# One 128x8 power for two norms of neighbouring groups in the third edge stage of a graph-network kernel

## What was changed

The two powers of a step become one of 128x8 values: row 0 holds the squares of the first norm of group g, row 1 the variance of the second norm of group g-1. DVE writes both rows into one tile (`vv[0]`), and a single count (`rs1`) stands for both results, with one more power of 128x4 at the end for the last group. `s2_ends` keeps its place at the head of the DVE step and waits for the joint power.

```diff
+            def s2_power(g, u, use):
+                apart(pool, *s2["mv1"](g + 1))
+                if isinstance(g, int) and g == 0:
+                    pool.tensor_tensor(rstd[0][u][:, 0, :], vv[0][u][:, 0, :], neg_half[:, 0:G], ALU.pow).then_inc(s2["rs1"].sem, 1)
+                else:
+                    apart(pool, *s2["var2"](g))
+                    pool.tensor_tensor(rstd[0][u][:, :, :], vv[0][u][:, :, :],
+                                       neg_half[:, :].rearrange("p (a b) -> p a b", a=2), ALU.pow).then_inc(s2["rs1"].sem, 1)
+
+            def s2_last_power(g, u, use):
+                if isinstance(g, int) and g == EDGE_GROUPS - 1:
+                    pool.wait_ge(*s2["var2"](g + 1))
+                    pool.tensor_tensor(rstd[0][1 - u][:, 1, :], vv[0][1 - u][:, 1, :], neg_half[:, 0:G], ALU.pow).then_inc(s2["rs1"].sem, 1)
+
             def s2_step(at):
-                at(4, power(1, s2, 2, of_variance, s2["var2"]))
-                at(3, power(0, s2, 1, of_squares, s2["mv1"]))
+                at(3, s2_power)
+                at(4, s2_last_power)
                 at(-1, gather_src(2, x2_table, seg[2]["agg"]))
...
+            def s2_squares(g, u, use):
+                dve.wait_ge(*s2["sq2"](g + 1))
+                dve.tensor_reduce(vv[0][u][:, 0, :], square2[u][:, :, :], mybir.AxisListType.X, ALU.add).then_inc(s2["mv1"].sem, 1)
+
             def s2_variance(g, u, use):
                 dve.wait_ge(*s2["mv2"](g + 1))
-                dve.tensor_scalar(vv[1][u][:, 0, :], mv[1][u][:, :, 1], LN_EPS / 4.0, None, ALU.add).then_inc(s2["var2"].sem, 1)
+                dve.tensor_scalar(vv[0][1 - u][:, 1, :], mv[1][u][:, :, 1], LN_EPS / 4.0, None, ALU.add).then_inc(s2["var2"].sem, 1)
 
             def s2_ends(g, u, use):
 
-                dve.wait_ge(*s2["rs2"](g + 1))
+                dve.wait_ge(*s2["rs1"](g + 2))
                 reuse(dve, s2["x"], g)
-                dve.tensor_tensor(root_end[u][:, :], rstd[1][u][:, 0, :], is_end[:, tiles_of(g)], ALU.mult).then_inc(s2["ends"].sem, 1)
+                dve.tensor_tensor(root_end[u][:, :], rstd[0][1 - u][:, 1, :], is_end[:, tiles_of(g)], ALU.mult).then_inc(s2["ends"].sem, 1)
...
-                at(3, sum_of_squares(0, square2, s2, 1, s2["sq2"]))
+                at(3, s2_squares)
```

More of the change, by code:

```diff
@@ L436, in build @@
         s1d = signals_by_buffer("w_in*16 x_in*16 x_st*16", E)
-        s2 = signals("tr xt l_mm r_mm gelu rows_mm fg_mm sq2 mv1 rs1 xb y st2 mv2 var2 rs2 ends=trs shift x", E)
+        s2 = signals("tr xt l_mm r_mm gelu rows_mm fg_mm sq2 mv1 xb y st2 mv2 var2 ends=trs shift x", E)
+        s2.update(signals("rs1", E + 1))
         s2d = signals_by_buffer("x_in*16 x_st*16", E)
```

## The computation

```python
def _L2_gnn_ref(x, edge_index, W_l, b_l, W_r, gamma, beta):
    agg = jax.ops.segment_sum(x[src], dst, num_segments=n)
    cnt = jax.ops.segment_sum(jnp.ones_like(src, dtype=x.dtype), dst, num_segments=n)
    mean = agg / jnp.maximum(cnt, 1.0)[:, None]
    f = mean @ W_l + b_l + x @ W_r
    f = jax.nn.gelu(f, approximate=False)
    f = _layer_norm(f, gamma, beta)
    return f + x

x = _layernorm(x + _L2_gnn_ref(x, edge_index, ...), axis=-1)
```

## The kernel as it stood

| what | value |
|---|---|
| median of 3 runs | 3187.17 us (3186.9 to 3188.09) |
| the profiled execution: its own time, its span | 3189.27 us, 3187.5 us |
| PE, DVE, ACT, POOL busy, whole span | 82%, 75%, 49%, 77% |
| stretch of 2150 to 2470 us (inside the third edge stage): POOL busy | 260.35 of 320 us |
| the same stretch: DVE, PE, ACT busy | 235.10, 243.34, 154.20 us |
| the same stretch: granted TensorE clock | 0.98 |
| the same stretch: idle of DVE ahead of `s2_y`, on POOL's power | 38.0 us, 45 times |
| the same stretch: idle of DVE ahead of `s2_ends`, on POOL's power | 33.5 us, 45 times |

### Profiler output for the unedited kernel

The page is one execution under the profiler, slowest core; times in us unless marked ns, Lnnn a source line. Parts: engine busy times, 40 slices in busy tenths (PEclk is TensorE's granted clock), DMA queues, the critical chain, the costliest instruction groups (busy, mean ns, idle before and its releaser), DMA issues. The chain is left out here.

```text
span 3187.5 us, 65575 instructions
## 1 busy us (share of the span) xinstructions
PE 2599.1 (82%) x13804; PEld 1836.6 (58%) x13804; DVE 2387.4 (75%) x9726; ACT 1571.4 (49%) x3540; POOL 2440.0 (77%) x2712
## 2 busy tenths in 40 slices
PE   3999999999986777777775888867777599999996
PEld 2666666666664444444443888855555466666663
DVE  6999999999976666666664888857777477777775
ACT  3888888888873333333333222224445244444443
POOL 8888888888867777777775777758887477777775
PEclk9999999999995555555555999989999799999998
DMA  4434444444425555555553666746655333333331
GB/s 108 149 141 141 149 149 144 139 148 149 147 108 153 142 149 147 148 154 151 153 152 114 190 205 194 207 135 161 168 163 153 87 87 92 95 95 97 98 98 48
DMA packets 426228, 438.93 MB, mean 138 GB/s; under 512 B 124619, under 2 KB 282304, under 8 KB 426175
## 3 DMA queue, kind: packets, MB, share of 16 engines
q1 hardware_dynamic: 379325, 354.03, 36.3%
q0 software_dynamic: 43968, 83.05, 10.1%
q10 hardware_dynamic: 2882, 1.28, 0.2%
HBM read 237.28 MB, written 208.53 MB: 140 GB/s over the span
## 5 line engine op out<-in xcount | busy, mean ns | idle before, releaser
L807 POOL DMA_INDIRECT bA<-x_table,idx x392 | 383.3, 978 | 128.0 <-issue 108.5
L961 ACT ACTIVATE square<-ps 128x512 f32<-128x512 f32 x294 | 177.5, 604 | 410.8 <-PE ps L1246 280.4
L1754 DVE SCALAR_TENSOR_TENSOR sums<-mask,sums,ps 128x128 f32<-128x128 bf16 x980 | 309.5, 345 | 80.4 <-PE ps L1219 62.4
L764 POOL TENSOR_TENSOR rstd<-mv,neg_half 128x4 f32<-128x4 f32 x245 | 254.8, 1040 | 111.3 <-DVE mv L1602 111.3
L1245 PE MATMUL ps<-w_center,sums 128*128 128x128 f32 x392 | 154.5, 497 | 190.8 <-DVE sums L1754 190.7
L756 POOL TENSOR_TENSOR rstd<-vv,neg_half 128x4 f32<-128x4 f32 x245 | 249.6, 1019 | 20.4
L807 POOL DMA_INDIRECT bW<-x_table,idx x196 | 190.8, 973 | 91.1 <-issue 46.3
L1245 PEld LDWEIGHTS ps<-w_center,sums 128*128 128x128 f32 x392 | 97.3, 308 | 281.9 <-issue 236.9
L839 POOL DMA_INDIRECT x_table<-bW,scat x196 | 202.7, 1034 | 74.3 <-issue 58.8
L1602 DVE TENSOR_REDUCE mv<-square 128x4 f32<-128x516 f32 (+1 forms) x294 | 198.2, 674 | 81.4 <-ACT square L961 81.4
L839 POOL DMA_INDIRECT out<-bF,scat x196 | 194.6, 993 | 81.8 <-issue 70.0
(11 more groups left out here) (317 smaller groups left out, 7940.6 us busy)
## 6 DMA issues: line engine op xcount, KB each, us to landing
x_table<-bF SPq DMA_DIRECT2D x196, 256.0 KB, 2.0
x_table<-bW SPq DMA_DIRECT2D x98, 264.0 KB, 2.4
bA<-in_x SPq DMA_DIRECT2D x98, 256.0 KB
x_table<-bD SPq DMA_DIRECT2D x98, 256.0 KB, 2.7
out<-bO SPq DMA_DIRECT2D x98, 256.0 KB
mask<-goes_on_line SPq DMA_DIRECT2D x196, 128.0 KB
bS<-same_run SPq DMA_DIRECT2D x98, 256.0 KB
bC<-x_table SPq DMA_DIRECT2D x98, 256.0 KB
```

Of the source, the lines that this page charges most:

```text
L764: pool.tensor_tensor(rstd[n][u][:, 0, :], values(n, u), neg_half[:, 0:G], ALU.pow).then_inc(s[f"rs{m}"].sem, 1)
L807: pool.indirect_dma_start(out=buf[u][:, j, :], out_offset=None, in_=table_, in_offset=bass.IndirectOffsetOnAxis(ap=idx[u][:, col + j:col + ...
L961: act.activation(target[u][:, :, 0:D], ps[u][source][:, :, :], ACT.Square, scale=scale).then_inc(done.sem, 1)
L1754: dve.scalar_tensor_tensor(sums[h][u][:, j, :], mask[u][:, j, :], before, ps[u][b][:, j, :], ALU.mult, ALU.add).then_inc(s["sums"].sem, 1)
```

## Measured

Run time went up by 0.97%.

The changed kernel takes 3218.85 us (median of 4 runs, 3216.82 to 3219.93) against 3187.63 us before: a ratio of 1.0097, 95% interval 1.0079 to 1.0114. That is slower, as forecast, by 31.2 us where 24 us was forecast; 3218.85 us lies 0.85 us above the range.

What follows compares the result with a forecast made beforehand. The ring through DVE and POOL was to bound the third edge stage: 5.29 + 0.15 + 1.64 + 0.28 + 0.16 = 7.52 us against 7.01, 0.51 us lost over 47 steps, about 24 us, giving 3211 us (range 3201 to 3218).

Steps and rivals of the forecast that it cites:

- the ring: Third edge stage, squares on DVE to power on POOL to DVE's next step: from 6.72 us to 7.52 us.
- POOL's own step: Third edge stage, two powers of 1.03 and 1.00 us become one of 1.64: falls by 0.39 to about 6.62 us.
- 0.9 was forecast: Third edge stage after the change: POOL waits 0.9 us in each step.
- 5.29 us of DVE work without a pause: DVE from the start of `s2_y` to the end of the squares, third edge stage: 5.29 us.
- a power of 1.64 us: The joint 128x8 power on POOL, now in place of the 1.00 us power: 1.64 us.
- 0.28 us from its end to DVE's next operation: From the power's end on POOL to DVE's start, read before the change as 2308.81 to 2309.09: 0.28 us.
- 0.15 us from the end of the squares to the power: From the squares' end on DVE to the power's start on POOL: 0.15 us, read from 2134.52 to 2134.67.
- its duration of 0.16 us: `s2_ends` on DVE now waits for the joint power and stands ahead of `s2_y`, adding 0.16 us.
- its loss a step by 47: Third edge stage: 0.51 us lost per step over 47 steps, about 24 us.
- The way to the other side: If DVE's step shrank so the ring stayed below POOL's 6.62 us: 48 steps gain 0.39 us, 19 us, about 3168 us.

## Afterwards

### Why the prediction had the direction right and the size too small

The forecast was a loss of 24 us, at 3211 us; the kernel lost 31.2 us, at 3218.85. The main cause of the loss is a ring through two engines that the change made longer than the work of the engine it relieved. In the third edge stage the step of DVE (VectorE) ends with the squares of the first norm, the power of -0.5 on POOL (GpSimd) needs them, and DVE's next step begins with what needs the power. Before, this ring was about 6.72 us and POOL's own work 7.01 us a step, so POOL set the pace. With one 128x8 power the ring is 7.79 us while POOL's work falls to about 6.67 us, and a step takes 7.79 us. With the squares moved ahead of the two DVE stages that don't need the power (`carry` and `s2_xb`), the changed kernel took 3165.34 us, 0.67% less than the kernel before (0.51% to 0.84%): it is the ring, not the price of the wide power, that cost the time. The same order in the kernel before, with its two narrow powers, saved nothing (3198.71 us).

Point by point:

- POOL's own step was to fall to about 6.62 us: right, and shown where the ring is out of the way: 6.67 us.
- The ring, until then the second bound, was to become the first: right. POOL waits 1.13 us ahead of its power in a steady step (0.9 was forecast).
- 5.29 us of DVE work without a pause, a power of 1.64 us, 0.28 us from its end to DVE's next operation: right; 5.29, 1.66 and 0.26 us.
- 0.15 us from the end of the squares to the power: wrong, 0.29 us. The figure came from the stage's start in the kernel before (2134.52 to 2134.67), where the power waited for one input. The joint power waits for two, and the change has it wait first for the squares, which come late, and then for the variance, which has long been there; the second wait is carried out only after the first. With the two exchanged the gap was 0.15 us, the step 7.65 us and the time 3214.24 us.
- `s2_ends`, a product of 128x4 values, was to put no more than its duration of 0.16 us ahead of `s2_y`: wrong, 0.29 us. The step that failed is to take an operation's duration for what it costs in a ring. `s2_y` waits for four semaphores of its own, and the likely reason is that an operation as short as `s2_ends` doesn't cover them; no run took one of these waits away, so this is not shown. That the price goes by the place is: moved behind `carry`, in addition to the exchange, `s2_ends` took 0.07 to 0.14 us up to the next operation, and the step fell from 7.65 to 7.55 us on the mean. The distance from the power's end to `s2_y` fell from 0.55 us to 0.29 and 0.39 us in turn.

These two terms are 0.14 and 0.13 us too small. The forecast ring was 7.52 us, and 7.52 + 0.27 = 7.79. The forecast multiplied its loss a step by 47, and that was too much: 30.6 us of stage at 0.78 us a step is as much as 39 steps, since the first and the last steps go by other bounds (the first four took 32.3 us together, and 32.2 before). With 39 the forecast loss of 0.51 us is 20 us and the missed 0.27 us is 11 us. That the forecast of 24 us came within 7.2 us of the measured 31.2 is in part luck: the count of steps, too high, made up for some of the ring, too short.

The Trainium skill, Perfetto Trace Analysis, section Identifying Dependency Chains, says that instructions that wait on several engines may have instructions inserted ahead of them that carry the further wait conditions. No run here shows such an insertion: both waits of the joint power are for DVE, and the kernel itself writes them as instructions ahead of the power. What the runs show is that their order counts, 0.29 us against 0.15.

The way to the other side that the prediction named was about 3168 us if the ring could be brought below POOL's own step. The kernel with `carry` and `s2_xb` behind the squares did that, at 3165.34 us; it takes the reordering, which the change lacks. That the two times lie so close is again in part luck: a steady step gained 0.34 us instead of the 0.39 counted, and about 4 us came from the first four steps of the stage, which were 28.0 us instead of 32.2.

### What to carry to other kernels

Before two small operations are merged to relieve the busiest engine, walk the ring through the engines that feed it: a merge gives both results at the time of the later input, and each consumer waits for the whole, so the longer operation and the consumers that used to hide behind it all enter the ring. Then put what the power needs early in its producer's step and what it doesn't need behind it, and wait for the late input last. See in the trace what now runs at the same time: the same order made the kernel with two narrow powers slower, 3198.71 us, and there the power of the variance started 0.04 us after `s2_xb` and took 1.55 us instead of 1.04. Price a short operation in a ring by the distance to the next operation's start, not by its duration.

### What the runs showed of the hardware

POOL's power takes longer when it starts during DVE's 128x512 addition (`s2_xb`, a row added to a tile). In the kernel before with `carry` and `s2_xb` behind the squares, the 128x4 power started 0.04 us after the addition and took 1.55 us instead of 1.04. In the changed kernel with the squares ahead of `s2_xb`, the 128x8 power started 0.37 us after it and took 1.84 us instead of 1.66. The kernel before has it too, in a step where POOL had waited for the variance (start, duration, what, [idle before]):

```profile
2371.70 0.69 DVE L1914 TENSOR_TENSOR bD<-bC,half_beta 128x512 f32<-128x512 f32 x1
2371.85 1.44 POOL L764 TENSOR_TENSOR rstd<-vv,neg_half 128x4 f32<-128x4 f32 x1 [0.70 <-DVE vv L1925]
```

There the power started 0.15 us after the addition and took 0.40 us longer than 1.04. In the three, start plus delay is the same: 0.04 + 0.51, 0.15 + 0.40 and 0.37 + 0.18 are 0.55 us each. So the power loses about what is left until 0.55 us after the addition's start. Where the power had been under way for 0.21 us when the addition began, in the changed kernel with both `carry` and `s2_xb` behind the squares, it took 1.68 us and the addition 0.69 us, both about as long as alone. DVE's reduction of the squares (2306.69 to 2307.37), under way when a narrow power of the kernel before started at 2306.78, didn't hold it (1.04 us). No run was made to isolate this; it is read from the traces.

The Trainium skill, SBUF — State Buffer, section SBUF: two separate sides, has DVE and GpSimd share one pair of SBUF ports: of a DVE operation with two SBUF inputs and a GpSimd operation that reads SBUF, the one that starts first has the pair for its whole length, and the other is blocked fully. The held-up powers agree in kind. The addition that ran 0.69 us wholly inside a power of 1.68 us does not: it was not blocked, and here the measurement decides.
